# The x1 rows of phase 0: scale moved to ScalarE, beta added in wide VectorE operations, loads and stores shifted by one step

## The edit

In phase 0 the operation that multiplied by the reciprocal and added beta (eight operations of 128x128 on VectorE) becomes eight activations on ScalarE that scale, and two VectorE additions of 128x512 that add beta. The reciprocal of unit b-1 now comes behind the sums of unit b, and the addition of beta one step later still. SyncE's step now issues the load of unit b+2 first and then the stores of unit b-2; one load is issued ahead of the loop, and the stores of the last unit behind it. The waits that keep `ds` and `d_rs` from being overwritten are on the scaling now. Phase 1 keeps its code, with the semaphore given as an argument. Units 0 to 47 take the new way.

```diff
+        d_scaled = sem("d_scaled")
@@ SyncE
             def phase0(b):
-                load_nodes(b.back(-1))
-                keep_nodes(b.back(1))
-
+                if b.within(0, N0 - 1):
+                    load_nodes(b.back(-2))
+                keep_nodes(b.back(2))
+
+            load_nodes(At(0, 1))
             each(sp, N0, 2, 1, phase0)
+            keep_nodes(At(0, N0 - 2))
@@ ScalarE
+            def d_scale(u):
+                if not u.within(0, N0 - 1):
+                    return
+                act.wait_ge(d_rss, u.n + 1)
+                if u.back(2).within(0, NU):
+                    act.wait_ge(d_kept[u.slot], u.back(2).times(32))
+                for t in range(8):
+                    ins = act.activation(dx1[u.slot][:, t, :], ds[u.slot][:, t, :], ACT.Identity, bias=zero[:, 0:1],
+                                         scale=d_rs[:, t:t + 1])
+                ins.then_inc(d_scaled, 1)
+
             def phase0(b):
                 d_deviation(b.back(1))
                 d_copy(b.back(-1), 0)
                 d_copy(b.back(-1), 1)
+                d_scale(b.back(1))
@@ VectorE
-            def d_sum(u, h):
+            def d_sum(u, h, read):
                 dve.wait_ge(d_y_ps, u.n * 2 + h + 1)
-                after(dve, d_x1, u.n - 1)
+                after(dve, read, u.n - 1)
-            def d_inverse(u):
+            def d_inverse(u, read):
                 dve.wait_ge(d_sds, u.n + 1)
-                after(dve, d_x1, u.n)
+                after(dve, read, u.n)
+            def d_beta(u):
+                if not u.within(0, N0 - 1):
+                    return
+                dve.wait_ge(d_scaled, u.n + 1)
+                for h in range(2):
+                    half = dx1[u.slot][:, 4 * h:4 * h + 4, :]
+                    ins = tt(half, half, beta[:, :].unsqueeze(1).to_broadcast([P, 4, D]), ALU.add)
+                ins.then_inc(d_x1, 1)
+
             def phase0(b):
-                d_inverse(b.back(1))
-                d_norm(b.back(1))
-                d_sum(b, 0)
-                d_sum(b, 1)
+                d_sum(b, 0, d_scaled)
+                d_sum(b, 1, d_scaled)
+                d_inverse(b.back(1), d_scaled)
+                d_beta(b.back(2))
                 d_bn(b, 0)
                 d_bn(b, 1)
                 d_aggr(b)
 
             each(dve, N0, 2, 1, phase0)
+            d_beta(At(0, N0 - 2))
@@ phase 1
-                d_inverse(u.back(1))
+                d_inverse(u.back(1), d_x1)
-                d_sum(u, 0)
-                d_sum(u, 1)
+                d_sum(u, 0, d_x1)
+                d_sum(u, 1, d_x1)
```

## The computation

```python
x = _layernorm(x + relu(segment_mean_per_relation(x[src]) @ W_rel + x @ W_root + bias))   # L0
h = relu(concat(x[src], x[dst], edge_attr) @ msg_W1 + msg_b1)
agg = segment_sum(h @ msg_W2 + msg_b2, dst)
u = relu(concat(x, agg) @ upd_W1 + upd_b1)
x = _layernorm(layer_norm(x + u @ upd_W2 + upd_b2, gamma, beta))                          # L1
```

## Baseline

| | |
|---|---|
| median of 3 executions | 2746.12 us (2744.49 to 2748.79) |
| profiled execution, its own time | 2749.65 us |
| its span | 2747.9 us |
| mean granted TensorE clock | 0.943 of full |
| busy over the span: PE / DVE / ACT / POOL | 82% / 85% / 57% / 61% |
| phase 0 in steady state | from about 110 us to about 431 us |

### One profiled run, no edit

How to read it: one execution, slowest core, us unless ns; L and a number is a source line. 1 busy time by engine, 2 the same in 40 slices (tenths; PEclk the granted TensorE clock), 3 DMA queues, 4 the chain that set the end, 5 groups by cost and what they waited for, 6 DMA issues and landing times. The chain is left out here.

```text
span 2747.9 us, 65677 instructions
## 1 busy us (share of the span) xinstructions
PE 2259.6 (82%) x14671; PEld 1729.4 (63%) x14671; DVE 2337.5 (85%) x10227; ACT 1562.6 (57%) x5159; POOL 1663.3 (61%) x1642
## 2 busy tenths in 40 slices
PE   0677876787777888876999999999999789999997
PEld 0555655566555555544777777777777667777775
DVE  7488887999997899977999999899999967778786
ACT  0122222444443555543888888888888845555554
POOL 3776402655655556563666666666666567777775
PEclk9987687999998999987999999999999989999998
DMA  1266664565565555573666666666666555555553
GB/s 28 87 240 243 231 230 174 190 202 199 190 204 189 188 199 188 195 140 111 203 210 201 210 212 205 200 214 210 202 215 211 171 146 148 146 147 146 145 142 79
DMA packets 336729, 493.97 MB, mean 180 GB/s; under 512 B 52893, under 2 KB 248470, under 8 KB 336654
## 3 DMA queue, kind: packets, MB, share of 16 engines
q1 hardware_dynamic: 282062, 391.88, 44.1%
q0 software_dynamic: 54592, 101.31, 14.0%
HBM read 262.65 MB, written 235.32 MB: 181 GB/s over the span
## 5 line engine op out<-in xcount | busy, mean ns | idle before, releaser
L707 PE MATMUL bank<-ident,dx 128*128 128x128 f32 x1568 | 257.7, 303 | 147.8 <-DMA dx<-in_x 98.4
L621 POOL DMA_INDIRECT ya<-in_edge_attr,trec x216 | 208.9, 967 | 263.6 <-DMA ya_d<-ya 212.7
L1085 ACT ACTIVATE junk<-bank,neg_off 128x256 bf16<-128x256 f32 (+1 forms) x416 | 219.0, 526 | 262.5 <-PE bank L710 258.9
L621 POOL DMA_INDIRECT xs<-in_x,trec x216 | 253.9, 1175 | 183.4 <-DMA trec<-trec_d 117.8
L1038 ACT ACTIVATE dT<-bank 128x512 f32<-128x512 f32 x196 | 117.1, 597 | 361.6 <-PE bank L707 361.6
L1141 ACT ACTIVATE dx<-ds,nm,rs 128x128 f32<-128x128 f32 x784 | 312.1, 483 | 7.2 <-DVE nm L1619 2.7
L707 PEld LDWEIGHTS bank<-ident,dx 128*128 128x128 f32 x1568 | 191.6, 153 | 189.8 <-issue 121.0
L621 POOL DMA_INDIRECT xd<-in_x,x_idx x196 | 186.7, 952 | 189.1 <-DVE as L1685 147.3
L624 POOL DMA_INDIRECT x_d<-ax,last_idx x196 | 223.0, 1138 | 94.1 <-issue 77.0
L624 POOL DMA_INDIRECT trec_d<-rec,t_i x196 | 205.4, 1048 | 103.7 <-issue 65.4
L621 POOL DMA_INDIRECT ya_s<-ya_d,ya_idx x196 | 191.5, 977 | 89.3 <-issue 59.1
(11 more groups left out here) (341 smaller groups left out, 6524.8 us busy)
## 6 DMA issues: line engine op xcount, KB each, us to landing
dx<-in_x SPq DMA_DIRECT2D x98, 512.0 KB, 4.4
x_d<-dx SPq DMA_DIRECT2D x98, 512.0 KB
x_nodes<-dx SPq DMA_DIRECT2D x98, 512.0 KB
dx<-x_nodes SPq DMA_DIRECT2D x98, 512.0 KB, 4.4
out<-dx SPq DMA_DIRECT2D x98, 512.0 KB, 3.0
ya_d<-ya SPq DMA_DIRECT2D x54, 520.0 KB, 4.8
wt<-in_L_gnn_W_rel SPq DMA_DIRECT2D x216, 64.0 KB
prev_r<-prev_d SPq DMA_DIRECT2D x98, 128.0 KB
```

The lines of the kernel that those rows point to most:

```text
L621: pool.indirect_dma_start(dst, None, table, bass.IndirectOffsetOnAxis(at, 0)).then_inc(s, 16)
L707: return pe.transpose(ps, rows_, ident[0:n, 0:n])
L1085: act.activation(junk[:, t % 2, 0:width], rank_ps[t % 2][:, 0:width], ACT.Relu, bias=neg_off[:, 0:1], accum_out=rank[b.slot][:, t:t + 1]). ...
```

## Measured

Run time went down by 1.5%.

The changed kernel took 2705.8 us (2702.39 to 2717.33, 3 executions) where the kernel before took 2746.12 us (2744.49 to 2748.79): ratio 0.9852, 95% interval 0.9806 to 0.9899. It is faster by about 40 us; 2736 us, with a range of 2724 to 2750, had been predicted. The direction was right and the gain four times the forecast.

What follows compares the result with a forecast made beforehand. Phase 0 alternates between VectorE's 6.38 us period at full clock and TensorE's 7.2 us at the lower; 28 x 0.37 = 10 us plus a few, less about 3 us at the end, gave 2736 us, range 2724 to 2750.

Steps and rivals of the forecast that it cites:

- at the lower clock TensorE fills 7.2 us, and nothing of the change helps: Phase 0, lower clock: TensorE's work plus its wait for ScalarE's copy fills about 7.2 us per unit, which stays.
- 6.38 us becomes 6.0: Phase 0, full clock: VectorE's 6.38 us period falls to 6.0 us, 28 x 0.37 = 10 us gained.
- a chain over two steps: Phase 0: sums wait for scaling, load for sums, next transposes for load; about 12 us over two units.
- The prices: Phase 0, per unit: ScalarE takes on 3.2 us of scaling, VectorE two wide additions at 0.68 us each, 1.4 us.
- VectorE's cycle: Phase 0: VectorE loses 2.19 us scaling and about 0.7 us waiting, gains 1.4 us; cycle some 5.0 to 5.6 us.
- The 0.7 us of waiting for the square root: Phase 0: VectorE's wait for the square root, about 0.7 us per unit, which the change would remove.
- The danger that was named: Phase 0: late ScalarE scaling or less TensorE clock keeps the period at 6.7 us; 2755 us, slower given 0.13.
- The stronger rival: Phase 0: ScalarE's 3.2 us scaling holds sums every unit, or TensorE's clock falls; 2755 us, slower given 0.13.
- The end of the phase: Behind phase 0's loop: last unit's scaling, beta and stores delay the read-back some 6 us; VectorE feels about 3 us.

## Review

### Why the prediction was wrong in size

**The main cause of the measured gain.** The steps of phase 0 got shorter by 1.0 us each on the mean, 6.67 to 5.67 us over 47 steps. Before, 34 of them took 6.38 to 6.70 us, and there VectorE set the step: its own work and its wait for ScalarE's square root. Kernels with one part of the change more each split the 41.9 us by which phase 0 shrank, from 334.8 to 292.9 us between its first sums and the issue of the record read-back: issuing the load of x ahead of the stores alone took off 7.9 us; putting reciprocal and scaling behind the sums, still on VectorE, another 15.0 us; moving the scaling to ScalarE and adding beta in wide operations the last 19.0 us, which has the longer end of the phase in it. The parts are not independent: with the load put back behind the stores in the changed kernel, phase 0 took 396.7 us, 103.8 more.

**The first step that failed: "at the lower clock TensorE fills 7.2 us, and nothing of the change helps".** The prediction put 40% of the units there, which is the share of time that the granted clock of 0.80 over 110 to 425 us puts at the lower level (1.2 GHz). It gave each of the other 28 units a gain of 0.37 us, and these slow ones a few us together. Only 13 of 47 steps were long before, 6.84 to 7.52 us, on the mean 7.07. The level did matter for them: five steps lay wholly at the lower one and took 6.84 to 7.16 us, ten lay wholly at the upper one (2.4 GHz) and took 6.47 to 6.56 us. In such a low stretch of the kernel before, ScalarE's first copies of two units stand 7.71 us apart, and ScalarE waits for TensorE, which does not wait for x there (start, us, engine, line; then a step of 7.1 us in this stretch and one of 6.5 us at the upper level: from:to, length, busy us and instructions of each engine, granted clock, DMA share and GB/s):

```profile
283.66 0.60 ACT L1038 ACTIVATE dT<-bank 128x512 f32<-128x512 f32 x1 [3.26 <-PE bank L707]
...
291.37 0.60 ACT L1038 ACTIVATE dT<-bank 128x512 f32<-128x512 f32 x1 [4.40 <-PE bank L707]
...
core 0: us, PE busy (x) PEld busy (x) DVE busy (x) ACT busy (x) POOL busy (x), PEclk, DMA share, GB/s
287.00:294.10 7.10, 6.33 (x25) 4.78 (x25) 5.90 (x28) 1.38 (x3) 5.27 (x7) 0.50 0.73 259
239.90:246.40 6.50, 4.88 (x34) 3.57 (x32) 5.81 (x28) 1.50 (x3) 4.88 (x6) 1.00 0.68 240
```

So TensorE did limit these steps, but far fewer of them than 40%. At the upper level the copies of two units came as close as 4.84 us, so TensorE could make up what it had lost, if x was there. Before, it often was not: TensorE had waited 2.90 us for x, up to 330.50 us, just ahead of a low stretch with steps of 7.16 and 7.15 us. And the change did help. With only the load moved ahead of the stores 44 of 47 steps took 6.37 to 6.61 us, three of them wholly at the lower level, at a granted clock of 0.81 over 120 to 370 us (0.77 before). In the changed kernel, at 0.90, no step lay wholly at the lower level and the longest took 6.54 us. The 13 long steps, from which at most a few us had been expected, gained 1.40 us each, 18 of the 47 us by which the 47 steps shrank. How much of that the earlier x brought and how much the higher clock, no run separates.

**The second: "6.38 us becomes 6.0".** The other 34 steps had a mean of 6.51 us and gained 0.84 us each, 29 us, where 0.37 us had been forecast for 28. Both ends were off. 6.38 was the distance of two scalings at one place, from 421.77 to 428.15 us; the prediction calls it the period at full clock, but most of it lay at the lower level (granted clock 0.60). The 6.0 came from a chain over two steps, load, transposes, copies, scaling, sums, load, put at 12 us. The chain exists, and it was rightly seen as new: 10.9 us at one place of the changed trace, 5.45 us a step. The prediction does not list the chain's terms. By an estimate the landing of x accounts for the difference: it took 4.74 us before, when the load was issued about 1 us behind two stores of 512 KB, and 3.46 us when issued 1.3 us ahead of them, and 10.9 us with 1.3 us more is 12.2. With the load put back behind the stores it took 4.75 us, and that kernel's 2810 us are 1.9% above the kernel before on the same chip.

The Trainium skill, page "DMA: Bandwidth & Descriptors", section "Queues, rings and completion order", says that the loads and stores which one engine issues go through one ring on each DMA engine, whose descriptors are consumed in order. The traces agree as far as they go: landing 4.74 us right behind the stores, 4.14 us with the stores 0.7 us behind the load, 3.46 and 3.48 us with them 1.3 and 2.4 us behind it. The order is not all of it: in the changed kernel with only one of eight tiles scaled the stores stood 1.3 us behind the load as well, and x took 4.45 us, at 299 GB/s. What set that is not shown.

**The prices were nearly right.** ScalarE's eight scalings took 3.17 us (3.2 forecast), two wide additions 1.24 us (1.4 forecast). VectorE's cycle was forecast at 5.0 to 5.6 us, but the terms given for it, 6.38 - 2.19 - 0.7 + 1.4, make 4.9 us; with one of eight tiles scaled 35 of 47 steps took 4.55 to 5.02 us. The 0.7 us of waiting for the square root was also a mean with one wait of 12.4 us in it; the other 45 come to 0.50 us each. The page "ScalarE: Activation LUTs" of the Trainium skill, section "What ACT_TABLE_LOAD costs", gives 280 ns + 0.833 ns for each element of a row with a bias operand, 93 ns for one more pointer operand and an overlap of 93 ns; by an estimate from it one scaling is 480 ns and eight are about 3.2 us. This trace has 481 ns and 3.17 us.

**The danger that was named did not come.** The stronger rival had ScalarE holding up the sums until nothing was gained, or the clock falling. ScalarE did hold up the sums, 38 times and 32.1 us in all, but the step was 5.67 us against 5.20 us with seven of the eight scalings left out, not 6.67. The granted clock in 120 to 370 us was not lower but higher, 0.90 against 0.77, while TensorE's longest wait for x fell from 3.6 to 1.3 us. The page "TensorE: Matmul & The Clock Gate", Part 1, of the Trainium skill says that the throttled state is the default and activity releases it; the direction agrees with that, and it was the assumption in this rival that went the other way. How much of the gain the clock brought by itself no run separates.

**The end of the phase.** It was forecast that the read-back would follow some 6 us later and that VectorE would feel 3 us of it. The read-back was issued 1.06 us behind the start of the last unit's sums before (430.25 to 431.31) and 8.29 us behind it after (380.97 to 389.26), so 7.2 us later. From the last unit's sums to VectorE's first operation of the sort it went from 14.4 us (430.25 to 444.67) to 19.1 us (380.97 to 400.04), so 4.7 us. From the first sums to the last unit's it went from 333.8 to 284.6 us, 49.2 us less, and 49.2 - 4.7 = 44.5 us is by how much the time from the first sums to the sort shrank.

### What to carry to other kernels

Sort the steps of a stretch by length and by granted level before giving them a limit: the share of time at the lower clock (40%) was not the share of steps that TensorE held (13 of 47), because TensorE made up at the upper level what it had lost, where its data came in time. And do not take the level for fixed: here it rose as the waits fell. When loads and stores share an issuing engine, put the load that the next step needs first and the stores, which nobody waits for soon, behind it; then price it with a landing time measured in such an order. And where an engine that works in order gets a new job behind one that waits for data, follow the whole ring: with the load issued about 2.7 us later behind the sums, and behind two stores, the same change cost 2% instead of winning 1.5%.

### What was not expected of the hardware

The landing of one 512 KB load moved between 3.46 and 4.75 us with the place of two 512 KB stores around it, at 199 to 277 GB/s; and it was not the busiest of these kernels that had the slowest loads (4.75 us at 199 GB/s, 3.46 us at 277). Phase 0 still sped up at 299 GB/s, in the kernel that scaled one tile in eight, though x then took 4.45 us to land.
